# Output gates of an LSTM step in a PSUM bank of their own, and the attention values in the misc bank

**Profile.** One profiled execution on the slowest core, in us unless ns is written; L12 is line 12 of the kernel. 1 busy time (PEld: TensorE's weight loads), 2 busy tenths in 40 slices (PEclk: granted clock), 3 DMA queues, 4 the chain that ended last, 5 costly groups with the idle time before them and its releaser, 6 DMA issues.

```text
span 2602.3 us, 140986 instructions
## 1 busy us (share of the span) xinstructions
PE 2366.1 (91%) x57464; PEld 1699.5 (65%) x57464; DVE 1939.7 (75%) x15711; ACT 1312.4 (50%) x6979; POOL 289.3 (11%) x527
## 2 busy tenths in 40 slices
PE   4787889999999999999999999999999999999898
PEld 2444466666666666666677666766776677677666
DVE  4777767777777777777777778887778778778343
ACT  1444435555555555555555555555555555555232
POOL 3455530000000000000000000000000000000110
PEclk8999999999999999999999999999999999999899
DMA  4211110000100011011110111111111111111111
GB/s 154 62 52 50 53 54 26 21 26 22 34 30 29 27 32 34 29 34 32 40 33 31 38 39 37 36 41 38 49 36 42 39 48 40 43 43 41 61 68 61
DMA packets 79225, 111.12 MB, mean 43 GB/s; under 512 B 8718, under 2 KB 45966, under 8 KB 78195
## 3 DMA queue, kind: packets, MB, share of 16 engines
q1 hardware_dynamic: 78580, 102.11, 11.7%
HBM read 21.07 MB, written 15.47 MB: 14 GB/s over the span
## 4 chain that ended last, share of the span: by engine, by line
PE 66%; DVE 24%; ACT 4%; issue 4%; DMA 1%; POOL 1%; SPq 0%; DVEq 0%; POOLq 0%
PE gates_ps L479 35%; PE scores_ps L520 12%; DVE gates_t L1036 11%; DVE products L1042 5%; ACT tanh_c L885 3%; PE scores_ps L508 3%; DVE q_head L1129 2%; PE misc_ps L637 2%; DVE h_ring L1060 2%; DVE mx L1028 2%; ACT gates L878 2%; PE misc_ps L638 1%; PE misc_ps L655 1%; PE misc_ps L698 1%; PE pv_ps L586 1%
## 5 line engine op out<-in xcount | busy, mean ns | idle before, releaser
L878 ACT ACTIVATE gates<-gates_t 128x6 f32<-128x6 f32 (+1 forms) x4096 | 733.1, 205 | 1048.6 <-DVE gates_t L1036 1025.6
L479 PE MATMUL gates_ps<-Wh,h_ring 128*2 128x128 f32 (+1 forms) x40960 | 1112.9, 252 | 37.3 <-DVE h_ring L1060 31.0
L1036 DVE STREAM_TRANSPOSE gates_t<-gates_ps 128x96 f32<-128x96 f32 (+1 forms) x4096 | 833.2, 236 | 348.2 <-PE gates_ps L479 331.4
L479 PEld LDWEIGHTS gates_ps<-Wh,h_ring 128*2 128x2 f32 x40960 | 773.1, 84 | 165.1 <-DVE h_ring L1060 68.5
L1042 DVE CUSTOM_DVE_ANT_1 products<-gates 128x4 f32<-128x4 f32 x4096 | 547.0, 171 | 3.2
L1060 DVE SCALAR_TENSOR_TENSOR h_ring<-gates,tanh_c 128x2 f32<-128x2 f32 x2048 | 365.5, 179 | 163.8 <-ACT tanh_c L885 146.3
L885 ACT ACTIVATE tanh_c<-gates 128x2 f32<-128x2 f32 x2048 | 418.7, 204 | 56.2 <-DVE gates L1042 44.2
L479 PE MATMUL gates_ps<-xp_st,pick_rows 128*2 128x128 bf16 x8200 | 294.4, 218 | 139.2 <-DVE gates_t L1036 107.7
L520 PE MATMUL scores_ps<-q_head,kst 128*128 128x128 f32 x2304 | 355.7, 291 | 19.7 <-DVE q_head L1129 18.4
L520 PEld LDWEIGHTS scores_ps<-q_head,kst 128*128 128x128 f32 x2304 | 289.7, 192 | 97.2 <-issue 58.4
L1042 DVE DVE_READ_ACCUMULATOR2_ANT gates<- 128x1 f32 x4096 | 336.8, 82 | 0.0
(11 more groups left out here) (141 smaller groups left out, 1802.8 us busy)
## 6 DMA issues: line engine op xcount, KB each, us to landing
wst<-Wqk SPq DMA_DIRECT2D x65, 256.0 KB, 2.4
gate_inputs<-xp_parts SPq DMA_DIRECT2D x51, 256.0 KB
xp_st<-gate_inputs SPq DMA_DIRECT2D x130, 96.0 KB, 2.0
x1st<-x SPq DMA_DIRECT2D x64, 128.0 KB, 2.2
kst<-kv_all SPq DMA_DIRECT2D x24, 256.0 KB, 2.3
vst<-kv_all SPq DMA_DIRECT2D x8, 512.0 KB, 2.9
kv_all<-kst SPq DMA_DIRECT2D x56, 64.0 KB, 1.8
vst<-kv_all SPq DMA_DIRECT2D x8, 448.0 KB, 3.2
```

What stands on the lines that cost most here:

```text
L479: last = mm(gp[b][LANES * j:LANES * j + BATCH, lo:hi], lhsT, rhs[:, at + lo:at + hi], start=start, stop=stop, skip_group_check=True, tile_ ...
L878: nc.scalar.activation(G[b][:, now, :, lo:hi].rearrange("p r g -> p g r"), Tsb[b][:, :].rearrange("p (g r) -> p g r", g=GATES)[:, lo:hi, 0 ...
L1036: v.transpose(Tsb[b][:, cols], gp[b][:, cols]).then_inc(done[b], 1)
```

**Timings so far.**

| | before |
|---|---|
| median of 3 runs | 2602.4 us (2601.2 to 2612.48) |
| profiled execution, its time | 2604.09 us |
| profiled execution, its span | 2602.3 us |
| PE (TensorE matmul) busy | 2366.1 us, 91% |
| DVE (VectorE) busy | 1939.7 us, 75% |
| ACT (ScalarE) busy | 1312.4 us, 50% |
| chain that ended last | PE 66%, DVE 24%, ACT 4%, issue 4% |
| of it, by line | PE gates_ps 35%, PE scores_ps (L520) 12%, DVE gates_t 11%, DVE products 5%, ACT tanh_c 3% |
| TensorE matmul waits of gates_ps | for DVE gates_t 107.7 us in 294, for DVE h_ring 31.0 us in 97 |

**Task.**

```python
def step(carry, xp_t):                      # x_proj = x @ Wx + b, all steps at once
    prev_h, prev_c = carry
    h_bar = xp_t + prev_h @ Wh              # (2, 1024)
    i, f, o = sigmoid(h_bar[:, 0:256]), sigmoid(h_bar[:, 256:512]), sigmoid(h_bar[:, 512:768])
    g = tanh(h_bar[:, 768:1024])
    next_c = f * prev_c + i * g
    next_h = o * tanh(next_c)
    return (next_h, next_c), next_h
x = x + lstm(x, cond_1024, ...)
q, k, v = split(x @ c_attn_w + c_attn_b)    # image key and value go in front of k and v
attn = softmax(mask(q @ k.T / sqrt(16)))    # causal: kj <= qi + 1
x = x + (attn @ v) @ c_proj_w + c_proj_b
```

**Patch.** The two output-gate squares leave the banks `gates_ps`, of which 96 columns are left, and go together (64 columns) into a new bank `gates_o_ps`, by matmuls that come last in the step. VectorE makes three transposes in a step (96, 96 and 64 columns) where it made four (96, 32, 96, 32); the one of the output gates stands ahead of the first cell product. The output gates are transposed into the tile that also holds the cells, and one tanh per half reads both. The bank is found by dropping `pv_ps`: attention values go through `misc_ps` (through `gates_o_ps` after the last step), the transpose of the row maxima through `scores_ps0`, and the filler matmuls through other score banks.

```diff
-        Tsb = [sb(f"gates_t{b}", [P, HALF]) for b in range(KT)]
-        G = [sb(f"gates{b}", [P, 2, BATCH, 8]) for b in range(KT)]
-        TC = [sb(f"tanh_c{b}", [P, BATCH]) for b in range(KT)]
+        Tsb = [sb(f"gates_t{b}", [P, IFG]) for b in range(KT)]      # IFG = 96
+        state = sb("state", [P, 2, STATE])
+        TOC = [sb(f"tanh_oc{b}", [P, 2, BATCH]) for b in range(KT)]
-        PV = bank("pv_ps")
+        gp_o = bank("gates_o_ps")
...
+            def output_gates(lhsT, rhs, start, stop):
+                gates = rhs.rearrange("p (j b c) -> p j b c", j=QUADS, b=KT)
+                for j in range(QUADS):
+                    last = mm(gp_o[LANES * j:LANES * j + BATCH, 0:KT * LANES].rearrange("r (b c) -> r b c", b=KT),
+                              lhsT, gates[:, j, :, IFG:HALF],
+                              start=start, stop=stop, skip_group_check=True, tile_position=(0, LANES * j))
+                return last
             def inject(step):
...
-                    group(b, pick[:, BATCH * k:BATCH * k + BATCH], xp_st[half], True, False)
+                    group(b, rows, xp_st[half], True, False)
+                output_gates(rows, xp_st[half], True, False)
...
                 def keep_warm():
-                    bank = S[0] if st in (8, 9) else PV
+                    bank = S[{8: 1, 9: 1, 10: 1, 11: 2, 12: 3}.get(st, 0)]
...
                         group(0, h[0], Wh[:, 0], False, False)
-                        group(1, h[0], Wh[:, 0], False, False, 0, HALF // 2)
+                        group(1, h[0], Wh[:, 0], False, False, 0, 2 * LANES)
                         pe.wait_ge(h_done[1], t + st + 1)
                         group(0, h[1], Wh[:, 1], False, True).then_inc(g_ready[0], 1)
-                        group(1, h[0], Wh[:, 0], False, False, HALF // 2, HALF)
+                        group(1, h[0], Wh[:, 0], False, False, 2 * LANES, IFG)
                         group(1, h[1], Wh[:, 1], False, True).then_inc(g_ready[1], 1)
+                        output_gates(h[0], Wh[:, 0], False, False)
+                        output_gates(h[1], Wh[:, 1], False, True).then_inc(o_ready, 1)
...
                         if st == 7:
-                            pe.wait_ge(misc_free, misc_use(ph, n, new, old, "q" if new else "sel"))
-                            mm(PV[:, 0:BLOCK], vimg_st[:, :], PTi[:, :], start=True, stop=False,
+                            open_misc("pv")
+                            mm(misc[:, 0:BLOCK], vimg_st[:, :], PTi[:, :], start=True, stop=False,
...
-                        nc.tensor.transpose(misc[:, 0:P], MT[:, :], ident[:, :]).then_inc(misc_ready, 1)
+                        nc.tensor.transpose(S[0][:, 0:P], MT[:, :], ident[:, :]).then_inc(max_ready, 1)
...
                         for b in range(KT):
-                            pe.wait_ge(t_done[b], t + st + 1)
+                            pe.wait_ge(ifg_done[b], t + st + 1)
+                        pe.wait_ge(o_done, t + st + 1)
                         inject(nxt)
...
-                        tanh_gates(0, 0, O_AT, ifg_done, th_done)
-                        tanh_gates(0, O_AT, GATES, t_done, tho_done)
-                        tanh_gates(1, 0, O_AT, ifg_done, th_done)
-                        tanh_c(0)
-                        tanh_gates(1, O_AT, GATES, t_done, tho_done)
-                        tanh_c(1)
+                        tanh_gates(0)
+                        tanh_gates(1)
+                        tanh_oc(0)      # waits for c_done[0]; reads output gates and cells, 128x4
+                        tanh_oc(1)
...
-                        dve.wait_ge(g_ready[0], t + st + 1)
-                        transpose(0, 0, O_AT, ifg_done)
-                        transpose(0, O_AT, GATES, t_done)
-                        dve.wait_ge(g_ready[1], t + st + 1)
-                        transpose(1, 0, O_AT, ifg_done)
+                        for b in range(KT):
+                            dve.wait_ge(g_ready[b], t + st + 1)
+                            v.transpose(Tsb[b][:, :], gp[b][:, 0:IFG]).then_inc(ifg_done[b], 1)
+                        dve.wait_ge(o_ready, t + st + 1)
+                        v.transpose(state[:, nxt, OUTS_AT:CELL_AT], gp_o[:, 0:KT * LANES]).then_inc(o_done, 1)
                         new_c(0)
-                        transpose(1, O_AT, GATES, t_done)
                         new_c(1)
                         for b in range(KT):
                             dve.wait_ge(tc_done[b], t + st + 1)
-                            v.scalar_tensor_tensor(ring[:, st, b, :], G[b][:, now, :, O_AT], 1.0, TC[b][:, :],
+                            v.scalar_tensor_tensor(ring[:, st, b, :], TOC[b][:, 0, :], 1.0, TOC[b][:, 1, :],
                                                    ALU.add, ALU.mult).then_inc(h_done[b], 1)
...
-                        last.then_inc(misc_free, 1)
+                        last.then_inc(q_ready, 1)
```

More of the change, by code:

```diff
@@ L52 @@
 NEG = -1e30
-G_AT, O_AT, ONES_AT, C_AT = 2, 3, 4, 6
+G_AT, O_AT, ONES_AT = 2, 3, 4
+IFG = O_AT * LANES
+OUTS_AT, CELL_AT, STATE = 32, 96, 160
 SCALE = HDIM ** -0.5
@@ L162, in lstm_attention @@
                                         for name in ("scores_ready", "scores_t_ready", "exp_done")]
-        max0_done, max_done, mt_done, pv_ready, oT_ready, OT_ready = sems(
-            "max0_done max_done mt_done pv_ready oT_ready OT_ready")
-        g_ready, ifg_done, t_done, th_done, tho_done, c_done, tc_done, h_done = [
+        max0_done, max_done, mt_done, max_ready, q_ready, pv_ready, oT_ready, OT_ready = sems(
+            "max0_done max_done mt_done max_ready q_ready pv_ready oT_ready OT_ready")
+        o_ready, o_done = sems("o_ready o_done")
+        g_ready, ifg_done, th_done, c_done, tc_done, h_done = [
             [sem(f"{name}{b}") for b in range(KT)]
-            for name in ("g_ready", "ifg_done", "t_done", "th_done", "tho_done", "c_done", "tc_done", "h_done")]
+            for name in ("g_ready", "ifg_done", "th_done", "c_done", "tc_done", "h_done")]
         block = ctx.enter_context(nc.Block())
@@ L200, in misc_use @@
             first = not inner(n)
-            names = (["q", "k", "img1", "v"] + ["init"] * first + ["max"]) * new + ["sel", "proj"] * old + ["img2"] * new
-            before = 8 * tiles_before(ph, n) + (ph - 1) + inner(n) - 2 * (not (ph == 1 and first))
+            names = (["q", "k", "img1", "v"] + ["init"] * first) * new + ["pv", "sel", "proj"] * old + ["img2"] * new
+            before = 8 * tiles_before(ph, n) + (ph - 1) + inner(n) - 3 * (not (ph == 1 and first))
             return before + names.index(name)
@@ L329, in body @@
                     sp.wait_ge(misc_free, misc_use(ph, n, new, old, "v") + 1)
-                    wait(sp, pv_ready, T)
+                    if old:
+                        sp.wait_ge(misc_ready, misc_use(ph, n, new, old, "pv") + 1)
                     sp.dma_start(vst[:, 0:B, :].rearrange("p k m -> p (k m)"),
@@ L370, in last_body @@
                 sp.wait_ge(misc_free, last_use(n, "v") + 1)
-                sp.wait_ge(pv_ready, T)
+                if not lead(n):
+                    sp.wait_ge(pv_ready, n + 1)
                 sp.dma_start(vst[:, :, :].rearrange("p k m -> p (k m)"), kv_all[:, m, SEQ:]).then_inc(vst_in, 16)
@@ L473, in _, with group @@
             mm = nc.tensor.matmul
-            def group(b, lhsT, rhs, start, stop, lo=0, hi=HALF):
+            def group(b, lhsT, rhs, start, stop, lo=0, hi=IFG):
                 for j in range(QUADS):
@@ L481, in group @@
                 return last
+            def output_gates(lhsT, rhs, start, stop):
[5 more added lines that the diff above has]
+                return last
             def inject(step):
                 half, k = divmod(step, STEPS // 2)
+                rows = pick[:, BATCH * k:BATCH * k + BATCH]
                 for b in range(KT):
-                    group(b, pick[:, BATCH * k:BATCH * k + BATCH], xp_st[half], True, False)
+                    group(b, rows, xp_st[half], True, False)
+                output_gates(rows, xp_st[half], True, False)
             pe.wait_ge(scaled, 1)
@@ L530, in image_scores_t, with values @@
                 mm(o, MT[:, MAX_ROW::LANES], ident[:, :], start=False, stop=True).then_inc(misc_ready, 1)
-            def values(blocks, total):
+            def values(bank, blocks, total):
                 for kb in blocks:
                     for j in range(QUADS):
-                        last = mm(PV[quad(j), 0:BLOCK], vst[:, kb, quad(j)], PT[:, j, kb, :],
+                        last = mm(bank[quad(j), 0:BLOCK], vst[:, kb, quad(j)], PT[:, j, kb, :],
                                   start=False, stop=kb == total - 1, skip_group_check=True,
@@ L606, in body @@
                         pe.wait_ge(img_made, st - 6)
+                        open_misc("img2")
                         for tile in range(TILES):
-                            last = mm(PV[0:QUADS, tile * P:(tile + 1) * P], VIMG_T[:, (st - 7) * TILES + tile, :],
```

(86 more changed lines are left out.)

**Effect.** Run time went up by 4.1%.

The kernel after the change takes 2712.7 us (median of 4 runs, 2707.8 to 2716.0) against 2605.5 us before on the same chip: a ratio of 1.041, with a 95% interval of 1.038 to 1.043. It is 107 us slower.

What follows compares the result with a forecast made beforehand. It took the recurrent chain to bound about half of the steps and TensorE those filled by scores. 2602 - 25 (chain) - 10 (lighter ScalarE and VectorE) + 18 (more TensorE instructions) = 2585 us, range 2545 to 2640.

Steps and rivals of the forecast that it cites:

- The chain: In steps with little attention work: first cell product at 1.30 us instead of 1.36, about 0.05 us kept over 500 steps.
- the 0.05 us counted on: Time expected to be saved in each of 500 steps bound by the recurrent chain, 25 us in all.
- The 25 + 10 us: Savings: 25 us from the chain over 500 steps, 10 us from fewer ScalarE and VectorE instructions where maxima delay VectorE.
- The instructions: More recurrent matmul and injection instructions in the same columns: 0.03 to 0.04 us in the other 500 steps, some 18 us.
- The other side: Narrow matmuls bound by issue: TensorE's part grows 0.10 us every step, about 2,665 us; slower by over 0.5% had 0.27.
- The shared misc bank at nothing: Sharing the misc bank, through which attention values now go, was priced at no time.

**Why the prediction was wrong.**

**The main cause.** The change gave TensorE 136 instructions a step where it had 96 (77,948 matmuls with as many weight loads, against 57,464), for the same columns. Its instruction stream then ran dry again and again: 226 gaps without any wait, 111.5 us together, in the recurrent matmuls and injections, where there had been 6 with 3.3 us. The 222 steps with a gap were 129 us longer than before, all others 18 us shorter. With the whole order of the change kept and the instructions brought back to 96 (part of the output gates left out for it) the kernel took 2533.6 us; with a single split of the change undone, 120 instructions and nothing left out, 2592.4 us; with the old order kept and the instructions raised to 136, 2904.2 or 2962.9 us, by which groups were split; the kernel before took 2600.2 to 2601.0 us beside them. So the number of instructions made the loss, and not the new order, which pays less for the same number than the old one.

**The gap is a wait for instructions; the trace shows it.** TensorE's instruction queue moves packets of 16,384 bytes, and 10.08 MB over the 157,600 entries of TensorE's queue (matmuls, weight loads and 1,704 others) are 64 bytes each, so a packet holds 256. All 239 gaps of 0.15 us or more in the kernel after, at whatever matmul, stand at the same place in the count of those entries by 256, and each ends 1.2 to 1.6 us after a packet has landed (by the times of the packets in the trace). A moment picked at random lies 0 to 4.6 us after the last landing. The six other kernels have their gaps at the same place of the 256. Why a packet comes when it does is not shown. The Trainium skill, "Runtime: NRT & Kernel Launch", section "Instruction fetch mechanics", says that an engine's instructions are refilled in blocks of 16 KiB, or 256; the trace's spacing agrees. The same section calls the cost of crossing a block "mostly hidden"; the kernel before agrees (6 gaps), the kernel after does not (226 in the recurrent matmuls and injections alone), and here the measurement decides.

**The chain: right.** The prediction had the first cell product at 1.30 us instead of 1.36 in a step without attention work, held up by the transpose of the output gates; it came at 1.31. The step went from 2.10 to 2.01 us, somewhat more than the 0.05 us counted on, as the writes of h follow the product more closely too. The 25 + 10 us that it priced for the chain and the lighter engines were, if anything, too little: with 96 instructions the new order was 67 us faster than before, though in a kernel that leaves part of the output gates out.

**The instructions: the step that failed.** The prediction saw the recurrent matmuls go from 40 to 56 and the injections from 8 to 12, and priced that at 0.03 to 0.04 us in 500 steps, 18 us, a price that it took from no row. It measured 179 us (2712.7 - 2533.6, across the two comparisons), ten times that. The mechanism was wrong as well: it charged the steps one by one, for each step's own instructions, and the steps do not pay so. A scores step without a gap takes 2.23 us before and 2.24 us after, and 2.24 us in the old order with 56 recurrent matmuls; over the whole kernel the steps without a gap are 0.05 us shorter than before in the median, as much as with the instructions back at 96. The cost comes in lumps of about half a microsecond (111.5 us in 226), in about every fifth step, and a step read from the kernel before, which has 6 of them, does not show it.

**The other side: right in sign, not in cause.** The strongest way to a slower kernel was said to be narrow matmuls bound by issue, 0.10 us in every step, 2665 us. The loss came out at about 0.10 us a step on average, but as gaps, not as longer matmuls; that the sizes agree is chance.

**The shared misc bank at nothing: no run speaks against it.** The kernel with 96 instructions shares it and is faster than before.

**What to carry to other kernels.**

In an unrolled kernel whose TensorE runs many small matmuls, count its instructions as a resource of its own, weight loads too: here, in phases 1 to 7 (a phase's time over the instructions that ran in it), 256 of them took 5.2 to 5.4 us before, with 6 gaps in the whole kernel, and 4.0 to 4.2 us after, with 226. Here splitting a matmul by columns kept its column time (1.06 us for 40 or 56 recurrent matmuls) and doubled its instructions; undoing a single split in the change, 16 instructions a step, gave back 120 us. In a profile the sign is idle time before an instruction in the middle of a group, released by nothing, at a constant spacing in instructions; in the page of the profile, the bytes of the instruction queue over the packet size tell how many such boundaries a kernel has (455 before, 615 after).

**What the runs showed of the hardware.**

I had not expected TensorE's instruction stream to limit a kernel whose instruction queue takes 1.5% of the DMA engines' time. How much it bears is no single rate: with 120 instructions a step the old order lost 208 us against its 96, the new order 59 us against its own 96 (part of the output gates left out there). The instructions came one packet ahead and no more: nearly every packet began to move only when the 256 instructions ahead of it had begun, 0.96 us after it in the kernel before and 1.26 us in the kernel after (medians), and took 1.0 to 1.1 us. With the 1.2 us at the least from landing to the end of a gap, that makes about 3.5 us after the change (an estimate from these medians), where 256 instructions last 4.05 us in the median, gaps included: little is left when a packet comes late. Before, they last 5.1 us.

Matmuls of 32 or 64 columns in four column tiles took no longer in sum than whole ones where no gap fell: 56 instructions of mixed width took the same 1.06 us as 40.
